# Attention of a vision transformer with experts: eight softmax batches per group, laid out group by group or across group borders

## What was changed

The loops over groups are written out. The last two batches of a group (and the weighing of the one before them) run between the q and k tiles of the next group, as do the projections of token tiles 1 and 2. The projection uses one bank, tile by tile, and its result is added to the residual tile by tile; the projection's bias is added to the whole residual beforehand by GpSimd. The ring of q and k tiles has three banks, scores have two banks and run three batches ahead, and the transposed probabilities have one bank. Tiles are shared out "ADD" (A is ScalarE, D is VectorE) in groups 0 and 1, and "ADA" in groups 2 and 3, where before it was eight A and then A and D in turn. The selection steps of "A" inside the attention stage go from 47 to 33, 13 of them between the q and k tiles of group 3. The masks (`blocks`) are waited for before the first scores and not before the first q and k tile.

```diff
-OWNER = "AAAAAAAADADADADADADADADA" + "AD"
-RING_BANKS = [2, 3, 4, 5]
-SCORE_BANKS = [2, 3, 0]
-PICKS_2 = [0, 0, 3, 3, 3, 3, 3, 6]
-PICKS_3 = [3, 3, 2, 2, 2, 2, 6, 6]
-AHEAD = 2
+OWNER = ["ADD" * 8, "ADD" * 8, "ADA" * 8, "ADA" * 8]
+PICKS = {(2, 4): 1, (2, 5): 4, (3, 0): 3, (3, 1): 4, (3, 3): 2, (3, 5): 6}
+PICKS_QK = 13
+AHEAD = 3
...
+            S, PT, QK, X = (B[0], B[5]), B[2], (B[3], B[4], B[5]), B[3]
...
 # SyncE
+                load_raw(sp, NQC)
                 sp.dma_start(qr[DR:KB, :, :], blocks[0:2]...).then_inc(s_blk, 16)
                 sp.dma_start(kr[DR:KB, :, :], blocks[2:4]...).then_inc(s_blk, 16)
-                load_raw(sp, NQC)
...
 # TensorE
+                for g in range(NG):
+                    first = g * NB
                     for i in range(NQK):
+                        tile(g, i)
+                        if g and i == 2:
+                            turn_probs(first - 2)
+                        if g and i == 3:
+                            weigh(first - 3)
+                        if g and i == 7:
+                            turn_probs(first - 1)
+                        if g and i == 8:
+                            weigh(first - 2)
+                        if g and i == 11:
+                            project(g - 1, 1, 0, 4)
+                        if g and i == 14:
+                            weigh(first - 1)
+                        if g and i == 19:
+                            project(g - 1, 1, 4, HEADS)
+                    if g:
+                        project(g - 1, 2, 0, 3)
+                    else:
+                        pe.wait_ge(s_blk, 32)
+                    scores(first)
+                    if g:
+                        project(g - 1, 2, 3, HEADS)
+                    scores(first + 1)
+                    scores(first + 2)
+                    for b in range(NB - 2):
+                        n = first + b
+                        turn_probs(n)
                         if b + AHEAD < NB:
+                            scores(n + AHEAD)
+                        if g and b == 2:
+                            x3_main(g - 1)
+                        if g and b == 4:
+                            x3_logits(g - 1)
+                        if b:
+                            weigh(n - 1)
+                        if g and b == 2:
+                            x3_rest(g - 1)
+                        if b == NB - 4:
+                            project(g, 0, 0, 4)
+                        if b == NB - 3:
+                            project(g, 0, 4, HEADS)
+                turn_probs(LAST - 1)
+                weigh(LAST - 2)
+                turn_probs(LAST)
+                weigh(LAST - 1)
+                project(NG - 1, 1, 0, HEADS)
+                weigh(LAST)
+                project(NG - 1, 2, 0, HEADS)
...
 # VectorE, per token tile of the projection
+        def add_rows(dve, g, t):
+            n = g * NT + t + 1
+            dve.wait_ge(s_proj, n)
+            dve.tensor_tensor(h_rows(g, t), proj_ps, h_rows(g, t), ALU.add).then_inc(s_hsum, 1)
+            dve.wait_ge(s_hsum, n)
+            dve.memset(spare, 0.0)
+            norm_stats(dve, ln, t, h_rows(g, t))
...
 # the stage after attention, VectorE
-                close(dve, Chain(dve, s_dve), NG - 1)
+                link = Chain(dve, s_dve)
+                add_rows(dve, NG - 1, NT - 1)
+                close_var(dve, link, NG - 1)
+                close_rows(dve, link, NG - 1)
                 dve.wait_ge(s_x3ps, 1)
                 dve.tensor_copy(x3Tr[0:DR, N - G:N], B[7][DR:128, 0:G]).then_inc(s_x3d, 1)
-                first_picks.n = sum(PICKS_2 + PICKS_3)
+                first_picks.n = sum(PICKS.values()) + PICKS_QK
                 first_picks.steps(3 * ROUNDS - first_picks.n)
```

More of the change, by code:

```diff
@@ L111, in steps, with norm_stats, norm_var @@
         self.n += count
[L114 to L118, removed]
+def norm_stats(dve, ln, t, src):
+    dve.bn_stats(ln["stats"][:, t, :], src).then_inc(ln["s_stat"], 1)
+def norm_var(dve, link, ln, turn, s_var, spare):
     dve.wait_ge(ln["s_stat"], turn * NT + NT)
@@ L640, in vit_moe_kernel @@
             s_zero = sem("s_zero")
-            s_qka = sem("s_qka")
-            s_qkd = sem("s_qkd")
+            s_hb = sem("s_hb")
+            s_qk = sem("s_qk")
+            s_ev = [sem(f"s_ev{k}") for k in range(3)]
             s_vin = [sem(f"s_vin{half}") for half in range(2)]
@@ L655, in vit_moe_kernel @@
             s_ol = sem("s_ol")
+            s_x3m = sem("s_x3m")
+            s_x3r = sem("s_x3r")
             block = st.enter_context(nc.Block())
[L658 to L664, removed]
+            S, PT, QK, X = (B[0], B[5]), B[2], (B[3], B[4], B[5]), B[3]
+            LAST = NG * NB - 1
             @block.sync
@@ L668, in load_v @@
                 def load_v(g, half):
-                    rows = v_dram[ds(g * G + half * G // 2, G // 2), :].rearrange("(n t) (j d) -> (t j) n d", t=9, j=HEADS)
+                    rows = v_dram[g * G + half * G // 2:g * G + (half + 1) * G // 2, :].rearrange(
+                        "(n t) (j d) -> (t j) n d", t=9, j=HEADS)
                     ns = slice(half * HB, (half + 1) * HB)
@@ L685, in _ @@
                 load_raw(sp, NQC + 1)
[L686 to L689, removed]
+                for g in range(NG - 1):
+                    sp.wait_ge(s_o, g * NB + NB // 2)
+                    load_v(g + 1, 0)
+                    sp.wait_ge(s_o, g * NB + NB)
+                    load_v(g + 1, 1)
                     store_x3(g)
@@ L693, in _, with tile, scores @@
             def _(pe):
[L694 to L714, removed]
+                def tile(g, i):
+                    if i >= 3:
+                        pe.wait_ge(s_ev[i % 3], 8 * g + i // 3)
+                    elif g and i == 0:
+                        wait(pe, s_sc, g - 1)
+                    elif g and i == 2:
+                        pe.wait_ge(s_sub, g * NB)
+                    cs, ts = slice(i * 128, (i + 1) * 128), slice(g * G, (g + 1) * G)
+                    in_parts(pe, QK[i % 3][:, 0:G], (x2h[:, ts], x2l[:, ts], x2s[:, ts]),
+                             (wh[:, cs], wl[:, cs], whh[:, cs], wrl[:, cs]), True, True, w_stationary=True).then_inc(s_qk, 1)
+                def scores(n):
+                    if n % NB == 0:
+                        for k in range(3):
+                            pe.wait_ge(s_ev[k], n + 8)
+                    if n >= 2:
+                        pe.wait_ge(s_sub, n - 1)
                     for p in range(BP):
-                        o = B[SCORE_BANKS[b % NSB]][0:PAIR, p * PAIR:(p + 1) * PAIR]
-                        ts = slice((b * BP + p) * 9, (b * BP + p + 1) * 9)
+                        o = S[n % 2][0:PAIR, p * PAIR:(p + 1) * PAIR]
+                        at = (n % NB * BP + p) * 9
+                        ts = slice(at, at + 9)
                         pe.matmul(o, qm[:, ts, :].rearrange("p t j -> p (t j)"),
@@ L741, in weigh, with project @@
                             cs = slice(p * PAIR, (p + 1) * PAIR)
-                            pe.matmul(B[6][:, cs], vm[:, b * BP + p, :], pt[:, b % 2, cs], start=True, stop=True)
+                            pe.matmul(B[6][:, cs], vm[:, b * BP + p, :], pt[:, n % 2, cs], start=True, stop=True)
                         cs = slice(2 * two * PAIR, 2 * (two + 1) * PAIR)
-                        n = b * BP + 2 * two
-                        ins = pe.matmul(B[7][:, cs], vr[:, n * DR:(n + 2) * DR], pt[:, b % 2, cs], start=True, stop=True)
+                        v = b * BP + 2 * two
+                        ins = pe.matmul(B[7][:, cs], vr[:, v * DR:(v + 2) * DR], pt[:, n % 2, cs], start=True, stop=True)
                     ins.then_inc(s_o, 1)
-                def project(g, t, batches, j0, j1):
-                    pe.wait_ge(s_ol, 3 * (g * NB + batches))
+                def project(g, t, j0, j1):
+                    pe.wait_ge(s_ol, 3 * (g * NB + (3, 6, 8)[t]))
+                    if j0 == 0:
+                        wait(pe, s_hsum, g * NT + t)
                     ts = slice(t * T, (t + 1) * T)
@@ L754, in project @@
                         cs = slice(j * D, (j + 1) * D)
-                        ins = in_parts(pe, proj_ps[t], (oh[:, j, ts], ol[:, j, ts], os_[:, j, ts]),
+                        ins = in_parts(pe, proj_ps, (oh[:, j, ts], ol[:, j, ts], os_[:, j, ts]),
                                        (ph[:, cs], pl[:, cs], phh[:, cs], prl[:, cs]), j == 0, j == HEADS - 1)
-                    return ins
-                def group(g):
-                    first = isinstance(g, int)
-                    for i in range(NQK):
[L762 to L775, removed]
-                        if b + AHEAD < NB:
[L777 to L780, removed]
-                        if b == NB - 2:
-                            if first:
@@ new lines, in project, with x3_main, x3_rest @@
+                    if j1 == HEADS:
+                        ins.then_inc(s_proj, 1)
+                def x3_main(g):
```

(165 more changed lines are left out.)

211 lines of the change are left out of this document (89 added, 122 removed).

## What the kernel has to compute

```python
h = tok(x)                                   # patches -> two dense layers with relu, 1152 tokens x 192
h = h + attn(layernorm(h), Wqkv, bqkv, Wproj, bproj)
h = h + ffn(layernorm(h), ...)               # 16 experts + shared expert
# attention: 32 images x 8 "heads"; the product is reshaped, not transposed, so one 72x72 block
# of scores covers 9 tokens x 8 heads (two blocks of 36 rows, kept apart by a mask)
attn   = softmax(q @ k.T) / sqrt(192)
out    = (attn @ v).reshape(...) @ Wproj + bproj
# experts: each takes its 144 best tokens
scores = sigmoid(x @ gate.T)
topk_score, topk_ids = top_k(scores.T, 144)
y      = sum over experts of topk_score * (silu(xg @ Wg) * (xg @ Wu)) @ Wd, added at topk_ids
```

## Where the time went without the edit

| | |
|---|---|
| time, median of 3 runs | 686.93 us (686.69 to 687.93) |
| profiled execution, its own time | 685.27 us |
| its span | 683.5 us |
| TensorE busy / VectorE / ScalarE / GpSimd | 86% / 55% / 36% / 25% |
| mean granted TensorE clock | 0.887 of full speed |
| last matmul of the first stage | 150.9 us |
| first q and k matmul of groups 0, 1, 2, 3 | 159.0, 225.1, 293.3, 366.5 us |
| last part of the attention stage | about 443 us |
| first expert matmul | 514.0 us |
| mean ScalarE eviction into `qr` or `kr` | 803 ns; a tile with w = 0 takes two |

### One profiled run, no edit

How to read it: one execution, slowest core, us unless ns; L and a number is a source line. 1 busy time by engine, 2 the same in 40 slices (tenths; PEclk the granted TensorE clock), 3 DMA queues, 4 the chain that set the end, 5 groups by cost and what they waited for, 6 DMA issues and landing times. The chain is left out here.

```text
span 683.5 us, 11772 instructions
## 1 busy us (share of the span) xinstructions
PE 585.5 (86%) x4384; PEld 549.6 (80%) x4384; DVE 376.2 (55%) x876; ACT 244.7 (36%) x463; POOL 167.6 (25%) x173
## 2 busy tenths in 40 slices
PE   5999899676899889988897879779709999999992
PEld 5988888556899889988897879758509999999992
DVE  3244242440653465336794687779965656665661
ACT  4460403005643665366424743152202222222220
POOL 0231404000240011001100011034315655655333
PEclk9999999988958995899688976889858999999997
DMA  8725131327122300330022000091004777777741
GB/s 286 219 54 156 47 105 47 104 86 157 14 52 52 62 2 7 55 58 0 3 52 49 13 0 0 0 259 41 13 19 120 202 184 216 220 202 194 192 119 13
DMA packets 38270, 62.78 MB, mean 92 GB/s; under 512 B 13812, under 2 KB 27828, under 8 KB 38228
## 3 DMA queue, kind: packets, MB, share of 16 engines
q1 hardware_dynamic: 33624, 58.71, 31.8%
q0 software_dynamic: 4608, 3.55, 3.1%
HBM read 51.62 MB, written 10.62 MB: 91 GB/s over the span
## 5 line engine op out<-in xcount | busy, mean ns | idle before, releaser
L1169 PE MATMUL bank<-xgm,wgm 128*128 128x144 f32 x384 | 82.0, 296 | 1.4 <-DMA wgr<-in_Wgu 0.6
L890 POOL TENSOR_TENSOR pr<-pr,ri 72x288 f32<-72x288 f32 x32 | 21.2, 663 | 249.7 <-DVE ri L933 249.7
L1170 PE MATMUL bank<-xgr,wgr 128*128 128x144 f32 x384 | 79.5, 289 | 0.0
L1169 PEld LDWEIGHTS bank<-xgm,wgm 128*128 128x128 f32 x384 | 60.7, 194 | 3.8 <-issue 1.3
L1170 PEld LDWEIGHTS bank<-xgr,wgr 128*128 128x128 f32 x384 | 61.1, 193 | 0.0
L742 PE MATMUL bank<-pt,vm 72*128 72x72 f32 x256 | 50.6, 335 | 11.7 <-DVE os L940 11.5
L1253 ACT ACTIVATE sl<-bank 128x288 f32<-128x288 f32 x48 | 19.7, 410 | 112.4 <-PE bank L1170 112.4
L742 PEld LDWEIGHTS bank<-pt,vm 72*128 72x128 f32 x256 | 47.0, 255 | 13.9 <-DVE os L940 12.3
L1319 POOL DMA_INDIRECT out<-ys,idx x32 | 49.1, 1534 | 13.0 <-POOL pspare L1316 8.1
L419 PE MATMUL bank<-xh,w1h 128*128 128x288 f32 x144 | 44.7, 310 | 7.2 <-DVE w1l L536 7.0
L1186 PE MATMUL bank<-wdh,ah 128*72 128x192 f32 x192 | 49.8, 259 | 0.7 <-DVE al L1378 0.7
(11 more groups left out here) (196 smaller groups left out, 1644.9 us busy)
## 6 DMA issues: line engine op xcount, KB each, us to landing
wgm<-in_Wgu SPq DMA_DIRECT2D x16, 768.0 KB, 5.0
wd<-in_Wd SPq DMA_DIRECT2D x16, 576.0 KB, 7.8
v_scratch<-vtok SPq DMA_DIRECT2D x12, 576.0 KB, 3.6
wgr<-in_Wgu SPq DMA_DIRECT2D x16, 384.0 KB, 6.6
vm<-v_scratch SPq DMA_DIRECT2D x8, 576.0 KB
xraw<-in_xT SPq DMA_DIRECT2D x3, 864.0 KB, 7.2
vtok<-in_W SPq DMA_DIRECT2D x6, 384.0 KB, 6.8
x3Tm<-in_Wqp SPq DMA_DIRECT2D x6, 384.0 KB, 3.4
```

The lines of the kernel that those rows point to most:

```text
L1169: pe.matmul(o, wgm[u][:, f:f + 128], xgm[u][:, :], start=True, stop=False)
L1170: ins = pe.matmul(o, wgr[u][:, f:f + 128], xgr[u][:, :], start=False, stop=True)
```

## Expected

The prediction took attention, VectorE's selection and the experts to run in series, with no engine full within attention. Savings of 33 us less costs of 15 made it 18 us faster, 669 us, range 652 to 684.

## On the chip

Run time went up by 3.2%.

| | before | after |
|---|---|---|
| time, median (four runs each, same chip) | 687.43 us (686.69 to 688.9) | 709.69 us (709.54 to 710.3) |
| ratio, 95% interval | | 1.0323 (1.0303 to 1.0342) |
| profiled execution, its own time / span | 685.27 / 683.5 us | 709.54 / 707.7 us |
| mean granted TensorE clock | 0.887 | 0.856 |
| first stage: end of its last matmul | 151.1 us | 152.5 us |

The kernel became 3.2% slower. The spans differ by 24.2 us, and five parts add up to that: the first stage 1.4 us (no part of the change: in the eight other profiles it ended at 150.2 to 150.9 us with the attention of before, and at 149.8 to 153.2 us with the changed one), attention 12.6, from its last matmul to the copy -1.2 (9.1 against 10.3 us), the rest of the first half's selection 11.7 (18.05 against 6.39 us), everything behind it -0.3 (223.2 against 223.5 us).

What follows compares the result with a forecast made beforehand.

Steps and rivals of the forecast that it cites:

- The steps behind attention: Between the copy after attention and the second half's selection: 14 more selection steps, 11.8 us, all on the path.
- Seven us saved at each of three borders: Stretches from border to border in attention: idle time filled by the other's work, 7 us less each, 21 in all.
- Part of the half-clock stretch filled: Attention's batches: part of TensorE's half-clock stretch filled by the other's work, counted within the 21 us for three borders.
- Seven us from the masks: Start of attention: the masks no longer stand ahead of the first tile, 7 us saved.
- Two us from sharing out group 0's tiles: Group 0 of attention: its tiles are shared more evenly, 2 us saved.
- Three us from steps that leave the batches: Batches of groups 2 and 3: selection steps that leave them are worth 3 us there.
- Three us for the ring, stalls and one more table load: Attention: waits on the three-bank ring, ScalarE's in-order stalls and one more table load a group cost 3 us.
- The forecast's way to the other side: Attention: in-order waits, half clock as long as before, borders give nothing; 9 us against 11.8 and 3, 693 us; slower 0.10.

## Looking back

### Why the prediction was wrong

The forecast was 18 us faster, 669 us; measured were 22.3 us slower, 709.69 us against 687.43 (ratio 1.0323). **The main causes**, nearly equal in the profiles: attention's last group takes 11.4 us longer (61.9 us in place of 50.5, counted from the first matmul that transposes its probabilities), for which the forecast had no term, and 14 more selection steps stand behind attention, 11.7 us, which it had. They became a loss because everything ahead of the last group, where the forecast had put 30 us of gain, came out level (241.7 us before, 242.9 after). Below, idle time is time in which TensorE has no matmul, and half-clock time is time at a granted clock of 0.50, worked out from the mean clock of a stretch.

**The steps behind attention: right.** The sum had 11.8 us for 14 steps on the path; the chain has 18.05 us between the copy and the second half's selection, where it had 6.39, so 11.7. With 47 steps inside the stage again the changed kernel took 701.5 us (ratio 1.0235), and attention was only 2.2 us longer.

**Seven us saved at each of three borders: this step failed.** The forecast took the idle time of the border and of two batches as gone once the two are mixed. In the three stretches from one group's first transposes to the next group's, TensorE was idle 5.6, 4.6 and 9.4 us before and 1.7, 6.0 and 9.3 us after: 2.6 us less in all, where 21 us less time had been forecast. The mixing did fill the border. In the second of these stretches the border became 3.5 us shorter, its idle time going from 3.9 to 1.2 us; but the batches ahead of it became 4.2 us longer, their idle time going from 0.7 to 4.8 us, in waits for the transposed probabilities in their one bank (1.7 us), for the low part of the product (1.6 us) and for the shared bank of the transposes (1.4 us), all new or longer. Nor were the last batches bare before the change: they stood between the projection's matmuls, at full clock. With no selection step in either kernel the stage up to the last group took 237.8 us before and 237.9 after.

**Part of the half-clock stretch filled: wrong in sign.** TensorE runs at 1.2 GHz in most of the batches and at 2.4 GHz where tiles and projection stand (mean granted clock 0.63 and 0.95 in these two parts of the stretch from group 1 to group 2 before the change), whose matmuls are dense (float32r, 192 to 288 columns; those of the batches nearly all float32, 72 to 144 columns). The change mixes batches into a stretch that was already fast. Fewer batches are left without dense matmuls beside them, and yet the slow stretches became longer: half-clock time in attention rose from 105 to 141 us (98 to 105 in three profiles without added matmuls of the order of before, 127 to 143 in four of the changed one). That it costs time was shown by adding work: with 240 dense matmuls more in the changed kernel's batches it fell to 694.35 us (ratio 1.0124), and the kernel before with 300 more to 681.53 us (0.9911); attention became 14.0 and 8.5 us shorter. The page "TensorE: Matmul & The Clock Gate" of the Trainium skill, Part 1, section "What's actually happening", says that the clock follows how busy TensorE has been lately and names the slow level as that of idleness. That there are these two levels the trace bears out; but from 270 to 275 us after the change TensorE is busy 5.00 of 5 us at 0.50, and here the measurement decides.

**The last group was left out: this step failed too.** The forecast had no term for it. No tiles follow it, so nothing can be mixed in at its end; but it still carries the previous group's norm, transposes and logits between its batches, where before most of that ran beside the q and k tiles. TensorE's idle time in it rose from 6.7 to 16.3 us and half-clock time from 27.2 to 40.8 us. Most of the idle time is spent waiting for the low part of the product (`os`), which VectorE makes; before:

```profile
PE bank L742 <- DVE os L940: 6.7, 3, 3.4
```

and after:

```profile
PE bank L737 <- DVE os L987: 9.2, 2, 4.9
```

The longer of the two waits is seen in VectorE's timeline after the change:

```profile
434.61 0.64 DVE L987 TENSOR_TENSOR os<-bank,os 64x144 fp32r<-64x144 f32 x2
435.28 0.76 DVE L101 MAX8 x3Tr<-x3Tr 16x8 f32<-16x576 f32 x1
...
439.53 0.74 DVE L105 MATCH_REPLACE8 x3Tr<-x3Tr 16x576 f32<-16x576 f32 x1
440.30 0.35 DVE L594 TENSOR_TENSOR h_all<-bank,h_all 96x192 f32<-96x192 f32 x1
...
441.44 0.64 DVE L987 TENSOR_TENSOR os<-bank,os 64x144 fp32r<-64x144 f32 x2
```

Six selection steps and a residual stand ahead of the low part that the next weighing needs, and TensorE waits 4.88 us for it. By the section "Engine vs sequencer instructions" of the Trainium skill's page "PSUM — Partial Sum Buffer", VectorE's queue is strictly first in, first out, and the trace agrees. Ahead of the other wait (4.4 us) stand the norm of the group before and three selection steps.

Yet the steps are not why this group lost more than before: without any step in either kernel it takes 52.6 us against 41.8, of which 6.5 us are idle time and 4.3 us busy time. Nor does one wait explain it. With the end of the last group in the old order its idle time fell to 11.6 us, its half-clock time rose to 47.9, and the kernel took the same 709.59 us. With dense matmuls added on top, the group was 57.1 us in the one profile taken; the kernel's median, 704.28 us (ratio 1.0286 against 1.0336), points the same way, but the intervals overlap. So shorter waits were taken back by the clock here. How the last 6.7 us divide among the single bank of transposed probabilities (two waits, 2.5 us), the transposes' bank (2.9 us) and the norm among the batches was not tried, and stays open. The 11.4 us themselves are 9.8 and 10.8 us in the two other pairs of profiles (with dense matmuls in the batches of both, with no steps in both); with 47 steps inside, the changed kernel's last group measured 58.9 us, and with only the start changed that of the order of before 53.0, so the size is known to a few us.

**Seven us from the masks: the step took the last releaser for the only one.** With the masks waited for later and nothing else changed, the first tile came 2.8 us earlier after the first stage and the time was 683.8 us (ratio 1.0005, known to about 4 us): behind the masks TensorE waits 5.0 us for its own sequencer.

**Two us from sharing out group 0's tiles: not there.** From the first tile to the first transposes group 0 took 31.3 us after against 24.5 before, 1.2 of it the third scores. The preparation of the projection's weights now stands among the tiles in ScalarE's order, where it waits 1.5 us for a transfer just ahead of the last `kr` tile, and TensorE waits 2.9 us for that tile. The next stretch gives most of it back, 63.9 us against 68.5.

**Three us from steps that leave the batches: about the right size, but not a gain.** Put back, the 14 steps made attention 2.2 us longer, which is within what single profiles differ by. But a step costs more in the new order: 33 steps in it cost attention 14.3 us, 47 in the old one 12.6 us, measured by taking all out.

**Three us for the ring, stalls and one more table load: too little.** From 151 to 400 us the waits for the one projection bank (5.5 us), the one bank of transposed probabilities (4.8) and the transposes' bank (2.9) come to 13.2 us. There was no further table load: ScalarE made 13 in attention before and 12 after.

The forecast's way to the other side named the half clock and the in-order waits, but at 693 us it had nothing for the last group.

### What to carry to other kernels

Before filling idle time at a border, add it up over one whole period, and ask whether the work that moves leaves new waits where it came from: here the border gained 3.5 us and the batches ahead of it lost 4.2. Cost a pipelined order for the last turn by itself, since nothing follows to mix with it. A new order may lose on the clock what it wins on waits, so read the granted clock of both stretches; and before work is moved behind a stage, compare its price there (0.83 us a step) with its price inside (0.16 to 0.43 us).

### What the runs showed of the hardware

- TensorE can be busy throughout and still be granted 1.2 GHz: 5.00 of 5 us busy at 0.50, from 270 to 275 us after the change and from 265 to 270 us before it, among float32 matmuls with 72 to 144 columns. Fifteen more float32r matmuls of 224 columns in each of five batches of a group (kernel before) and of four (changed kernel) raised the clock of the stretch from group 0 to group 1 from 0.83 and 0.78 to 1.00, and the stretch became 3.9 us shorter before (68.5 to 64.6) and 5.4 us after (63.9 to 58.5), the added work included.
- At the start of the attention stage TensorE waited 4.92 to 4.98 us for its sequencer (seven profiles), in the written-out kernel and in the one with loops alike, once the wait for the masks was out of the way.
